# A graph attention layer: one chunk's loads issued among the table's stores, and one load moved to a later step

## The chip, the core and the metric

The program runs on one core of a Trainium2 chip. The core has five engines that run side by side and wait for each other through semaphores: TensorE (PE in the profile; PEld is its weight load), VectorE (DVE), ScalarE (ACT), GpSimd (POOL) and SyncE (SP). SP computes nothing here; it issues nearly all transfers between HBM and the on-chip memory, and 16 DMA engines carry them out. GpSimd issues the gathers, which fetch rows of HBM by a list of indices. The metric is the device time of one execution in microseconds (us), as the median of the runs.

## What is computed

The layer has 6,250 nodes and 100,000 edges that are sorted by their destination. With `h` the normalised node rows (128 numbers each, four heads of 32), the reference is, cut to what matters:

```python
h_src = (X @ W_src.T).reshape(n, H, D)
h_dst = (X @ W_dst.T).reshape(n, H, D)
e_src = einsum('nhd,hd->nh', h_src, attn_src)
e_dst = einsum('nhd,hd->nh', h_dst, attn_dst)
a  = edge_softmax(leaky_relu(e_src[src] + e_dst[dst]), dst, n)
h_neigh = segment_sum(a[:, :, None] * h_src[src], dst, n)
h_edge = (X_edge @ W_edge.T).reshape(-1, H, D)
e_edge = einsum('ehd,hd->eh', h_edge, attn_edge)
a2 = edge_softmax(leaky_relu(e_edge + e_dst[dst]), dst, n)
h_edge_agg = segment_sum(a2[:, :, None] * h_edge, dst, n)
# with h = relu(layernorm(x)) as X:
out = x + h_dst + h_neigh + h_edge_agg
```

`edge_softmax` is a softmax over the edges that share a destination.

## The kernel before, in words

**Node phase, about the first 49 us.** The nodes are taken as 49 tiles of 128 rows. They are read (L360), normalised, turned and projected by TensorE, and ScalarE copies the projected rows of 136 numbers (the 128 of `h_src`, and the two logit parts of four each) to `rows_out`, which lies in `hot_memory` (`node_rows`, L835). SP stores them to a `table` in HBM, four tiles to a store: thirteen stores at L413, the last of one tile, each after a wait for `node_rows`, which ScalarE counts. Behind the 49 node tiles come 24 raw tiles: for the first 24 edge tiles GpSimd gathers rows of `x` itself (L531), which then go through the same normalisation and projection straight into `rows`, so that they do not need the table.

**Edge phase.** The edges are 49 chunks of 16 tiles of 128 edges, 20 us apart. For a chunk SP loads the edge rows `xe` (1 MB), the destination runs `runs` (192 KB), the list of sources `idx` (8 KB, one for each chunk) and two small windows of the table. `xe`, `runs`, `rows` and `he` have three buffers each, so chunk c reuses those of chunk c-3. GpSimd gathers the table rows of the sources: one indirect DMA for each tile (L560). TensorE projects the edges, VectorE computes the softmax over the runs (L1168 to L1225) and the weighted messages `msg` (L1129 to L1133), and TensorE sums them by one-hot matrices. Chunk 0 and half of chunk 1 are the 24 raw tiles; GpSimd's own gathers from the table begin with tile 8 of chunk 1.

**What sets the order around the change.** Each engine runs its own list of instructions in the order in which it is written; there is no scheduler.

- GpSimd: raw gathers, six normalisations (L547), a wait until all fourteen stores to the table have landed (`table_out`; the fourteenth is a row block of zeros, L409), then the gathers. The first half of chunk c waits for the first half of the messages of chunk c-3, which frees the buffer `rows`, and each chunk waits for its `idx`.
- SP: the loads of `x` and of constants (L389 to L396, among them `line`, 392.5 KB), the table's stores, chunk 0's `xe` and `runs`, three `idx` loads (chunks 2, 3 and 4), then a wait for `table_out` and for the nine constant loads, the windows of chunk 0, and the loads of chunk 1. Then come the steps. Step 1 loads for chunk 3 and stores the sums `xn` (3.2 MB) twice, to `base` (L431) and to `out` (L432). Step 2 loads for chunk 4, reads back rows of `base` for chunks 0 to 2 (`base_rows`, L402), waits for `fill_out` and stores the first results (L441). Step 3 begins with `idx` of chunk 5 (L354).
- VectorE: at chunk 45 it runs `order_check`, which takes differences of `line` to test that the destinations are sorted. This is the only reader of `line`. `finish` (L1096, L1098) adds `base_rows` to a result; its first use, for chunk 0, stands in chunk 2.

Of the kernel before, what the change touches and what calls it, by code (L numbers as in the profile page):

```python
# [47 lines left out]
BUFS = 3  # L48
# [4 lines left out]
def gnn_program(nc, x, src_t, dst_t, dst_runs, half_marks, tile_marks, dst_line, edge, w_src, w_dst, w_edge,  # L53
# [18 lines left out]
    with ctx:  # L72
# [34 lines left out]
        line = sb("line", [P, tiles + 1], I32)  # L107
# [53 lines left out]
        def ht(t, n=1):  # L161
# [60 lines left out]
            hot_ready turned_ready turned_out proj_ready he_ready same_ready keep_ready chain  # L222
            z_ready zt_ready ends_ready across_in across_ready start_ready shifted_ready drop_ready
            weights_ready rescale_ready diag_ready factors_ready wt_ready msg_ready
            agg_done agg_out carried final_link half_result result_ready windows_out part_link part_ready quarter_ready
            any_fill any_in any_ids any_fetched any_turned any_z any_zt any_spread any_logits any_below any_exps
            any_msg any_agg any_new any_put any_step
            read_back0 read_back1 final_step sum_added out_ready out_done""".split()
# [118 lines left out]
        def _(sp):  # L347
# [39 lines left out]
                    sp.dma_start(window[:, q, s, 0, :], table[bass.ds(first, P), ROW:NROW]).then_inc(window_in[2 * q + s], 16)  # L387

            sp.dma_start(dst_sb[:, :], dst_t).then_inc(S["marks_in"], 16)  # L389
            sp.dma_start(line[:, :], dst_line).then_inc(S["marks_in"], 16)  # L390
            for k in range(3):
                sp.dma_start(hm_i[:, k, :], half_marks[k:k + 1, :].to_broadcast([P, halves])).then_inc(S["marks_in"], 16)
            for k in range(2):
# [16 lines left out]
            for b, some in enumerate(quad):  # L410
                sp.wait_ge(S["node_rows"], some[-1] + 1)
                part = bass.ds(some[0], len(some))
                sp.dma_start(table_tiles[:, part, :], rows_out[:, part, :]).then_inc(S["table_out"], 16)  # L413
            load(0, 0, 0)
            for c in range(BUFS + 2):
                if not raw_tiles(c):
                    load_idx(c, c % BUFS)
            sp.wait_ge(S["table_out"], 16 * (len(quad) + 1))
            sp.wait_ge(S["marks_in"], 16 * 9)
            load_windows(0, 0, 0)  # L420
            load(1, 0, 1)
            load_windows(1, 0, 1)
# [20 lines left out]
            def step(c, i, q):  # L443

                if isinstance(c, int) and c == 0:
                    return
                after = ahead(c, i, q, 2)
                if after:
                    hold(S["z_ready"], c)
                    hold(S["proj_ready"], c * len(packs))  # L450
                    if not (isinstance(c, int) and c < BUFS):
                        load_idx(after[0], after[2])
                    load(*after)
                    load_windows(*after)
                if isinstance(c, int) and c == 1:
                    store_base(fills[0])
                    sp.wait_ge(S["b_proj"], 2 * TILES // QUAD)
                    load_edges(2, 0, 2)
                    for some in fills[1:]:
                        store_base(some)  # L460
                    return
                if isinstance(c, int) and c == 2:
                    sp.wait_ge(S["base_out"], 16 * (len(fills) + 1))
                    for n in range(3):
                        load_base(n, 0, n)
                    sp.wait_ge(S["fill_out"], 16 * (len(fills) + 1))
                else:
                    hold(S["result_ready"], c - 2)
                    load_base(c, i, q)
                store_windows(c - 2)  # L470
# [457 lines left out]
        def _(v):  # L928
# [69 lines left out]

            def first_marks():

                v.wait_ge(S["marks_in"], 16 * 9)
                v.tensor_tensor(rel[:, :].rearrange("p (u t) -> p u t", t=HALF),
                                dst_sb[:, :].rearrange("p (u t) -> p u t", t=HALF),
                                bc(hm_i[:, 0, :], 2, HALF), ALU.subtract).then_inc(S["rel_ready"], 1)
                v.wait_ge(S["consts_done"], 10)
                v.wait_ge(S["rel_ready"], 1)
# [12 lines left out]

            def order_check():  # L1020

                v.tensor_tensor(line_steps[:, :], line[:, 1:tiles + 1], line[:, 0:tiles], ALU.subtract
                                ).then_inc(S["line_step"], 1)
                v.tensor_reduce(extremes[:, 1:2], rel[:, :], AX.X, ALU.min).then_inc(S["line_step"], 1)
# [387 lines left out]
```

## Time and profile before

| | before |
|---|---|
| median of 3 runs | 1017.7 us (1015.26 to 1018.24) |
| profiled execution, time | 1016.27 us |
| its span | 1014.4 us, so 1.9 us lie around it |
| PE busy | 894.2 us (88%) |
| DVE busy | 796.4 us (79%) |
| POOL busy | 747.4 us (74%) |
| ACT busy | 347.5 us (34%) |
| DMA, mean | 142 GB/s |

The busy time of an engine leaves out the moments between its instructions. POOL's 74% is nearly all gathers, and the time between two gathers is put down as "issue", which is time in which the engine waited for nothing that the profile shows. All times in rows are counted from the span's start. The rows on which the argument rests stand in a section of their own below.

### The profile page before, as it was taken

What the parts mean: (1) busy time and instruction counts of PE and PEld (TensorE: products, weight loads), DVE (VectorE), ACT (ScalarE), POOL (GpSimd) and SP (SyncE); (2) the same over time, 40 slices, a digit from 0 to 9 for tenths busy, and PEclk for the clock granted to TensorE, in tenths of its full rate; (3) what the DMA queues carried; (4) which work ended last, traced back from release to release, by engine and by line L of the source; (5) the groups of instructions that cost most, each with busy time, mean ns of one, the idle gap of its engine ahead of it and who ended that gap; (6) DMA issues with size and microseconds to landing.
All of it is one profiled execution on the core that took longest, in us unless ns stands there. A gap on an engine that the chain in (4) does not pass through costs nothing.

```text
span 1014.4 us, 21888 instructions
## 1 busy us (share of the span) xinstructions
PE 894.2 (88%) x5608; PEld 748.5 (74%) x5608; DVE 796.4 (79%) x2177; ACT 347.5 (34%) x793; POOL 747.4 (74%) x797
## 2 busy tenths in 40 slices
PE   5889899999999988888998899889898988898897
PEld 4787777787877777766776777677677867776686
DVE  7787788888888777867787777777677867777886
ACT  6942233343323323322342333233322322332231
POOL 6777777777777777777777777777777777777770
PEclk9999999999999999999999999999989999999999
DMA  9769454454544444543454454345444544444430
GB/s 260 235 187 323 140 160 133 122 170 117 168 122 135 154 118 125 165 117 115 133 157 116 117 155 135 115 120 161 126 115 127 164 117 117 141 149 115 119 77 20
DMA packets 116188, 143.67 MB, mean 142 GB/s; under 512 B 39872, under 2 KB 97104, under 8 KB 109888
## 3 DMA queue, kind: packets, MB, share of 16 engines
q1 hardware_dynamic: 90704, 88.99, 27.6%
q0 software_dynamic: 25024, 54.35, 20.8%
q8 instruction: 12, 0.20, 0.1%
q14 instruction: 16, 0.13, 0.0%
q10 hardware_dynamic: 432, 0.00, 0.0%
HBM read 126.80 MB, written 16.46 MB: 141 GB/s over the span
## 4 chain that ended last, share of the span: by engine, by line
POOL 50%; issue 19%; PE 16%; DVE 9%; SPq 2%; DMA 1%; ACT 1%; POOLq 0%; DVEq 0%; ACTq 0%
POOL rows L560 48%; PE proj_ps L657 6%; PE agg_ps L708 6%; POOL rows L531 2%; PE turn_ps L645 1%; SPq L432 1%; SPq L431 1%; PE agg_ps L718 1%; DVE msg L1133 1%; DVE msg L1130 1%; DVE wt_ps L1214 1%; DVE run_max L1215 1%; PE agg_ps L628 1%; DVE wt_ps L1181 1%; DVE run_max L1182 1%
## 5 line engine op out<-in xcount | busy, mean ns | idle before, releaser
L560 POOL DMA_INDIRECT rows<-table,idx x758 | 717.7, 947 | 232.0 <-issue 229.8
L708 PE MATMUL agg_ps<-msg,hot_memory 128*128 128x264 f32 x1564 | 412.9, 404 | 0.6 <-DVE xn L1269 0.6
L708 PEld LDWEIGHTS agg_ps<-msg,hot_memory 128*128 128x128 f32 x1564 | 291.5, 199 | 43.7 <-DVE xn L1269 0.8
L657 PE MATMUL proj_ps<-w_edge_t,xe 128*128 128x132 f32 x1564 | 271.2, 310 | 0.2 <-ACT turned L853 0.2
L657 PEld LDWEIGHTS proj_ps<-w_edge_t,xe 128*128 128x128 f32 x1564 | 239.9, 191 | 12.8 <-ACT turned L853 0.5
L853 ACT ACTIVATE turned<-turn_ps 128x512 bf16<-128x512 f32 x196 | 116.7, 596 | 352.2 <-PE turn_ps L645 343.7
L865 ACT ACTIVATE he<-proj_ps 128x432 f32<-128x432 f32 (+1 forms) x293 | 138.6, 490 | 104.4 <-PE proj_ps L658 104.3
L658 PE MATMUL proj_ps<-window,turned 128*128 128x12 bf16 x782 | 133.7, 171 | 0.0
L645 PE MATMUL turn_ps<-ident,hot_memory 128*128 128x128 f32 x782 | 126.2, 285 | 0.0
L1041 DVE TENSOR_TENSOR hot_memory<-wt_ps,rel 128x1024 f32<-128x1024 f32 x98 | 118.9, 1215 | 0.1
L1133 DVE TENSOR_TENSOR msg<-he,wt_ps 128x1024 f32<-128x1024 f32 (+1 forms) x100 | 118.8, 1188 | 0.0
L1130 DVE TENSOR_TENSOR msg<-rows,wt_ps 128x1024 f32<-128x1024 f32 (+1 forms) x100 | 118.5, 1185 | 0.0
L1168 DVE TENSOR_REDUCE scan_ps<-he 128x64 f32<-128x192 f32 x49 | 18.6, 379 | 107.3 <-DMA rows<-table,idx 87.8
L645 PEld LDWEIGHTS turn_ps<-ident,hot_memory 128*128 128x128 f32 x782 | 88.8, 144 | 10.3 <-issue 1.5
L890 ACT ACTIVATE agg_sb<-agg_ps 128x264 f32<-128x264 f32 x98 | 37.4, 382 | 141.9 <-PE agg_ps L718 141.9
L658 PEld LDWEIGHTS proj_ps<-window,turned 128*128 128x128 bf16 x782 | 76.5, 98 | 0.0
L671 PE MATMUL scan_ps<-ident,z 128*128 128x128 f32 x49 | 15.2, 310 | 47.2 <-DVE z L1173 47.2
L671 PEld LDWEIGHTS scan_ps<-ident,z 128*128 128x128 f32 x49 | 6.9, 141 | 61.9 <-DVE z L1173 60.5
L1129 DVE COPY msg<-wt_ps 128x64 f32<-128x64 f32 (+1 forms) x100 | 26.5, 265 | 30.9 <-PE wt_ps L693 30.3
L689 PEld LDWEIGHTS scan_ps<-rescale_diag,ones 8*128 8x128 f32 x98 | 14.5, 185 | 44.2 <-DVE rescale_diag L1225 42.0
L689 PE MATMUL scan_ps<-rescale_diag,ones 8*128 8x8 f32 x98 | 19.0, 264 | 24.6 <-DVE rescale_diag L1225 23.5
L677 PEld LDWEIGHTS scan_ps<-ends,group_sel 128*8 128x8 f32 x98 | 4.8, 87 | 45.1 <-DVE ends L1184 45.1
(137 smaller groups left out, 854.6 us busy)
## 6 DMA issues: line engine op xcount, KB each, us to landing
xe<-edge SPq DMA_DIRECT2D x49, 1024.0 KB
rows<-table,idx POOLq DMA_INDIRECT x758
runs<-dst_runs SPq DMA_DIRECT2D x49, 192.0 KB
base_rows<-base SPq DMA_DIRECT2D x98, 64.0 KB
out<-result SPq DMA_DIRECT2D x94, 64.0 KB
table<-hot_memory SPq DMA_DIRECT2D x12, 272.0 KB
base<-xn SPq DMA_DIRECT2D x3, 1024.0 KB, 10.6
out<-xn SPq DMA_DIRECT2D x3, 1024.0 KB
```

Of the source, the lines that this page charges most:

```text
L560: g_.indirect_dma_start(out=rows[0:held, q, t, :], out_offset=None, in_=table[:, :], in_offset=bass.IndirectOffsetOnAxis(ap=idx[0:held, id ...
L645: last = pe.transpose(turn_ps[m % 2][:, j * P:(j + 1) * P], hot[:, q, 4 * m + j, :], ident[:, :])
L657: pe.matmul(proj_ps[n % 2][:, o:o + ROW], xe[:, q, t, :], w_edge_t[:, :], start=True, stop=True)
L658: last = pe.matmul(proj_ps[n % 2][:, o + ROW:o + HROW], turned[:, t, :], high[:, q, t // HALF, :, :].rearrange("p a h -> p (a h)"), start= ...
L689: pe.matmul(scan_ps[:, P + 4 * TILES:P + 4 * TILES + G], ones8[:, :], rescale_diag[:, :], start=True, stop=True).then_inc(S["factors_ready ...
L708: pe.matmul(agg_ps[s][:, 0:G * GC], hot[:, q, t, :], msg[:, t, :, :].rearrange("p g k -> p (g k)"), start=(t == s * HALF), stop=False)
L853: act.activation(turned[:, 4 * m:4 * m + n, :], turn_ps[m % 2][:, 0:n * P].rearrange("p (a f) -> p a f", a=n), ACT.Copy).then_inc(S["turne ...
L865: act.activation(he[:, q, some[0]:some[-1] + 1, :], proj_ps[n % 2][:, 0:len(some) * HROW].rearrange("p (a f) -> p a f", f=HROW), ACT.Copy) ...
L890: act.activation(agg_sb[:, s, :], agg_ps[s][:, 0:G * GC], ACT.Copy).then_inc(S["agg_out"], 1)
L1041: v.tensor_tensor(hot[:, q, s * HALF:(s + 1) * HALF, :], bc(steps_ps, 1, HALF), bc(rel[:, bass.ds((2 * c + s) * HALF, HALF)], 2, P), ALU.i ...
L1130: v.tensor_tensor(msg[:, a:b, 0:HEADS, 0:DH], rows[:, q, a:b, 0:P].rearrange("p t (h k) -> p t h k", k=DH), w[:, :, 0:HEADS, :].to_broadca ...
L1133: return v.tensor_tensor(msg[:, a:b, HEADS:G, 0:DH], he[:, q, a:b, 0:P].rearrange("p t (h k) -> p t h k", k=DH), w[:, :, HEADS:G, :].to_br ...
```

## The change

Three things are edited.

1. The load of `line` leaves the constants in front of the table's stores. It is issued in step 2, after the wait for `fill_out`, and has a semaphore of its own, `line_in`, for which VectorE waits at the head of `order_check`. The two waits for the constants count eight loads and not nine.
2. The loads `xe` and `runs` of chunk 0 and the `idx` loads of chunks 2, 3 and 4 are issued after the eighth of the thirteen stores to the table, and not after the thirteenth.
3. Nothing else moves; no engine but SP has another order of instructions, and VectorE has one wait more.

```diff
             sp.dma_start(dst_sb[:, :], dst_t).then_inc(S["marks_in"], 16)
-            sp.dma_start(line[:, :], dst_line).then_inc(S["marks_in"], 16)
...
                 sp.dma_start(table_tiles[:, part, :], rows_out[:, part, :]).then_inc(S["table_out"], 16)
-            load(0, 0, 0)
-            for c in range(BUFS + 2):
-                if not raw_tiles(c):
-                    load_idx(c, c % BUFS)
+                if b == len(quad) - 6:
+                    load(0, 0, 0)
+                    for c in range(BUFS + 2):
+                        if not raw_tiles(c):
+                            load_idx(c, c % BUFS)
             sp.wait_ge(S["table_out"], 16 * (len(quad) + 1))
-            sp.wait_ge(S["marks_in"], 16 * 9)
+            sp.wait_ge(S["marks_in"], 16 * 8)
             load_windows(0, 0, 0)
...
                     for n in range(3):
                         load_base(n, 0, n)
                     sp.wait_ge(S["fill_out"], 16 * (len(fills) + 1))
+                    sp.dma_start(line[:, :], dst_line).then_inc(S["line_in"], 16)
...
             def first_marks():
 
-                v.wait_ge(S["marks_in"], 16 * 9)
+                v.wait_ge(S["marks_in"], 16 * 8)
...
             def order_check():
 
+                v.wait_ge(S["line_in"], 16)
                 v.tensor_tensor(line_steps[:, :], line[:, 1:tiles + 1], line[:, 0:tiles], ALU.subtract
```

`len(quad)` is 13, so `b` is 7 there. The order of SP's instructions around the table's stores (`hot_memory` holds the projected rows, `hm_i` the marks that the windows are addressed by), before:

```order
L389 DMA dst_sb<-dst_t 128x784
L390 DMA line<-dst_line 128x785
L392 DMA hm_i<-half_marks 128x98 x3
...
L413 DMA table<-hot_memory 128x4x136 x12
L413 DMA table<-hot_memory 128x136
L373 DMA xe<-edge 128x2048
L377 DMA runs<-dst_runs 128x384
L354 DMA idx<-src_t 128x16 x3
L386 TENSOR_LOAD hm_i
```

and after:

```order
L389 DMA dst_sb<-dst_t 128x784
L391 DMA hm_i<-half_marks 128x98 x3
...
L412 DMA table<-hot_memory 128x4x136 x8
L373 DMA xe<-edge 128x2048
L377 DMA runs<-dst_runs 128x384
L354 DMA idx<-src_t 128x16 x3
L412 DMA table<-hot_memory 128x4x136 x4
L412 DMA table<-hot_memory 128x136
L386 TENSOR_LOAD hm_i
```

Five loads now stand ahead of the last five stores, and nothing stands between the last store and the read of `hm_i` that follows the wait for the table.

The second place is SP's step 2, from the last of the six `base_rows` loads to the head of step 3, before:

```order
L402 DMA base_rows<-base 128x128
L439 TENSOR_LOAD hm_i
L439 ISA x2
L441 ISA
L441 DMA out<-result 128x128
...
L354 DMA idx<-src_t 128x16
```

and after:

```order
L401 DMA base_rows<-base 128x128
L467 DMA line<-dst_line 128x785
L439 TENSOR_LOAD hm_i
L439 ISA x2
L441 ISA
L441 DMA out<-result 128x128
...
L354 DMA idx<-src_t 128x16
```

One transfer of 392.5 KB now stands behind the `base_rows` loads and ahead of the first stores of results and of the `idx` load of chunk 5.

## Rows read from the trace of the kernel before

**Rows 1.** The page, parts 4 and 5: the chain's shares, and the gathers.

```profile
POOL 50%; issue 19%; PE 16%; DVE 9%; SPq 2%; DMA 1%; ACT 1%; POOLq 0%; DVEq 0%; ACTq 0%
...
L560 POOL DMA_INDIRECT rows<-table,idx x758 | 717.7, 947 | 232.0 <-issue 229.8
```

**Rows 2.** Timeline of POOL, 35 to 135 us: start, duration, what, [idle before, releaser].

```profile
35.53 4.76 POOL L547 TENSOR_SCALAR normal<-rows,moments,spread 128x128 f32<-128x128 f32 x6
41.30 1.03 POOL L560 DMA_INDIRECT rows<-table,idx  x1 [1.01 <-DMA table<-hot_memory]
...
50.48 2.27 POOL L560 DMA_INDIRECT rows<-table,idx  x1 [0.30 <-issue]
...
92.99 0.94 POOL L560 DMA_INDIRECT rows<-table,idx  x1 [0.30 <-issue]
...
113.25 0.94 POOL L560 DMA_INDIRECT rows<-table,idx  x1 [0.59 <-issue]
```

**Rows 3.** Timeline of DVE, 90 to 93 us.

```profile
90.94 1.21 DVE L1133 TENSOR_TENSOR msg<-he,wt_ps 128x1024 f32<-128x1024 f32 x1
```

**Rows 4.** Timeline of DVE, 100 to 116 us.

```profile
105.14 0.43 DVE L1096 TENSOR_TENSOR wt_ps<-base_rows,wt_ps 128x256 f32<-128x256 f32 x1 [2.03 <-DMA base_rows<-base]
...
111.26 1.22 DVE L1133 TENSOR_TENSOR msg<-he,wt_ps 128x1024 f32<-128x1024 f32 x1
```

**Rows 5.** The chain that ended last, 74 to 114 us: start, duration, what.

```profile
76.77 5.56 SPq L432
...
100.83 4.28 DMA base_rows<-base
```

**Rows 6.** The chain that ended last, 700 to 960 us.

```profile
931.77 2.53 DMA rows<-table,idx
```

**Rows 7.** Timeline of SP's transfer issues, 0 to 110 us.

```profile
39.29 0.43 SPq L373 DMA_DIRECT2D xe<-edge  x1
...
40.24 1.61 SPq L354 DMA_DIRECT2D idx<-src_t  x3
...
109.48 0.35 SPq L354 DMA_DIRECT2D idx<-src_t  x1
```

**Rows 8.** Timeline of SP in narrow stretches: the eighth and the thirteenth store.

```profile
30.55 0.37 SPq L413 DMA_DIRECT2D table<-hot_memory  x1
...
38.90 0.35 SPq L413 DMA_DIRECT2D table<-hot_memory  x1
```

**Rows 9.** Busy time by stretch; the last three columns are PEclk, DMA share, GB/s.

```profile
31.00:39.00 8.00, 5.59 (x42) 4.61 (x40) 6.49 (x44) 7.22 (x22) 7.04 (x9) 1.00 0.76 216
39.00:40.00 1.00, 1.00 (x9) 1.00 (x10) 0.96 (x9) 0.79 (x3) 1.00 (x2) 1.00 0.20 63
40.00:44.00 4.00, 3.81 (x32) 3.43 (x31) 1.24 (x5) 3.93 (x12) 2.38 (x4) 1.00 0.83 277
...
84.00:88.00 4.00, 3.98 (x23) 3.34 (x24) 2.35 (x8) 1.20 (x2) 2.83 (x4) 1.00 1.14 359
...
106.00:108.00 2.00, 0.38 (x2) 0.00 (x0) 1.86 (x7) 0.00 (x0) 1.39 (x3) 1.00 0.42 113
```

**Rows 10.** Timeline of DVE, 44 to 54 us.

```profile
47.97 0.20 DVE L1065 TENSOR_TENSOR window<-window 128x8 f32<-128x8 f32 x1
...
51.66 0.96 DVE L1016 TENSOR_SCALAR tile_keep<-tile_keep 8x1568 f32<-8x1568 f32 x1
```

**Rows 11.** Line L531, the raw gathers, with their time to landing.

```profile
L531 POOL DMA_INDIRECT rows<-x,idx x24: 940/944/1174, 5.3 to 34.5; - x24
...
DMA to landing us min/median/max: 2.5/3.3/3.5
```

**Rows 12.** Timeline of DVE, 31 to 45 us.

```profile
38.39 0.86 DVE L950 BATCH_NORM_STATS2 bn<-rows 128x6 f32<-128x128 f32 x4
```

**Rows 13.** Line L354, the three index loads of 39 to 43 us.

```profile
DMA to landing us min/median/max: 5.0/5.0/5.0
```

**Rows 14.** Line L354, the index load at 147 us.

```profile
DMA to landing us min/median/max: 1.7/1.7/1.7
```

More of the change, by code:

```diff
@@ L224, in gnn_program @@
             weights_ready rescale_ready diag_ready factors_ready wt_ready msg_ready
-            agg_done agg_out carried final_link half_result result_ready windows_out part_link part_ready quarter_ready
+            agg_done agg_out carried final_link half_result result_ready windows_out part_link part_ready line_in quarter_ready
             any_fill any_in any_ids any_fetched any_turned any_z any_zt any_spread any_logits any_below any_exps
```

## The prediction, made before the changed kernel ran

> **What bounds the kernel now.** I read the page first. The chain that ended last gives POOL 50% and "issue" 19%, and the group of 758 gathers has a mean of 947 ns with 229.8 us of issue between them [rows 1]. That is 717.7 + 229.8 = 947.5 us, or 1.25 us for each gather, in a span of 1014.4 us: from the first gather on, GpSimd does nothing else. The page cannot say whether anything ever holds it up, so I went through its timeline gather by gather. The first begins at 41.30 [rows 2], and the longer intervals among the 757 are soon listed. The gather at 50.48 took 2.27 us and not 0.94, which is 1.33 more. The seven before it took 50.48 - 41.30 = 9.18 us for 8.75 us of pace, 0.43 more. And the first gather of chunk 5, at 113.25, has 0.59 us ahead of it instead of 0.30, 0.29 more. That is 2.05 us in all; after 113.25 only remainders of a tenth are left. The chain near the end goes from a gather's landing (931.77, 2.53 us) into VectorE [rows 6]: the last four chunks are computed from there at VectorE's and TensorE's own pace. So the end is the start of chunk 5 on GpSimd plus a stretch of 1014.4 - 113.25 = 901.1 us that the change does not touch. A microsecond counts only if it moves that start.
>
> Two paths arrive at this start. One is GpSimd's own, 16 gathers of chunk 4 from 92.99 on: 92.99 + 16 x 1.248 = 112.96. The other is the buffer: chunk 5 reuses that of chunk 2, whose first messages end at 111.26 + 1.22 = 112.48 [rows 4], 0.77 before the gather. At chunk 4 the same sum is 90.94 + 1.21 = 92.15 [rows 3] against 92.99 [rows 2], 0.84, with no idle time added. So a gather follows its message after some 0.77, and the message path ends last, by 0.29 at chunk 5, and is level to 0.07 at chunk 4. What the message path hangs on is read from the chain between 74 and 114 us: SP's transfers of `xn`, one of which holds the queue for 5.56 us, then the landing of `base_rows` after 4.28 us [rows 5], for which VectorE sat idle for 2.03 us [rows 4]. That path starts from VectorE's and TensorE's work on chunk 0 and from the raw tiles, not from the table.
>
> The profiled execution took 1016.27 us, 1.9 more than its span and 1.4 less than the median of 1017.7. A measurement of this kernel can tell about 0.3%, 3 us, from no change.
>
> **The change, part by part.**
>
> *The load of `line` goes from the front.* It frees one issue of SP, 0.43 us by that of `xe` [rows 7], and 402 KB of transfers. The stores behind it wait for ScalarE's copies: from the eighth at 30.55 to the thirteenth at 38.90 [rows 8] they come every 1.67 us and take 0.37 each to issue, so SP is not what they wait for. I count 0. If part of the 402 KB still stood in the queue when the raw gathers ran, those would land up to 402 / 277 = 1.5 us earlier; GpSimd, which paces them, would not issue them earlier.
>
> *Five loads go among the stores.* SP's side first. They took from 39.29 to 40.24 + 1.61 = 41.85 [rows 7], 2.56 us. Put behind the eighth store they run from 30.97 to 33.53, so the ninth store, due near 32.2, is issued 1.3 us late; the tenth is due near 33.9, and from there on all are on time. So SP costs nothing at the end of the stores. The transfers do. They are 1024 + 192 + 24 KB, 1.27 MB. From 40 to 44 us, where they ran before, the DMA engines were busy for 0.83 x 4 = 3.3 us and moved 277 x 4 = 1.11 MB [rows 9], 0.33 MB for each busy us, so they are worth 3.8 us. From 31.5 to 38.9 the share was 0.76 [rows 9]: 7.4 x 0.24 = 1.8 us were idle, and since shares of 1.14 occur [rows 9], up to 7.4 x 0.34 = 2.5 may be had. So 1.3 to 2.0 us of work stand ahead of the last store when it is issued at 38.90. In 39 to 40 the engines were busy for 0.20 us only [rows 9], so that store itself began near 39.7 before; now it begins between 40.2 and 40.9. The table is complete 0.5 to 1.2 us later. I take 0.9. As bounds: nothing absorbed is +3.8; and if GpSimd's 1.01 us after the normalisations (they end at 35.53 + 4.76 = 40.29 [rows 2]) was a wait for a store slowed by `xe` right behind it, the best is 1.01 - 0.30 = -0.7.
>
> That loads wait behind each other in SP's queue is shown here by the three index loads of 8 KB: issued right behind 1.2 MB, they landed after 5.0 us [rows 13], where one at 147 us took 1.7 [rows 14].
> The Trainium skill (DMA: Bandwidth & Descriptors, Queues, rings and completion order) says that SP owns one ring on each of the DMA engines, that descriptors are consumed in ring order, and that an engine takes turns between rings. It speaks against this edit: the last five stores share the ring of the 1 MB load, GpSimd's gathers do not. The sum by it is the one above; by a free mixing of all transfers the last store would be about on time. The trace agrees with it on the index loads.
>
> *What a later first gather costs.* GpSimd would start at 42.2. Its eighth gather would begin at 51.4 and not at 50.48. In before that gather ended at 52.75, 0.13 us after VectorE's `tile_keep` operation, which ran from 51.66 to 52.62 [rows 10]. If this operation is what held it, then the eighth gather begins at 51.4 in the new order, is held until the same 52.75, and the ninth starts at 53.05 as before: a delay of up to 1.3 us vanishes there. If instead the crowd of transfers held it (chunk 0's and chunk 1's edges, both in flight at 40 to 49 us), half of that crowd is gone and the stall shrinks, by up to 1.33 + 0.43: GpSimd is then 0.9 - 1.8 = -0.9 us, early. At chunk 5 both come to the same, because the message path holds the start at 113.25: the first has 0.29 us to spare, the second 1.2. Bounds of this term at chunk 5: 0, and +0.6 if nothing is absorbed (0.9 - 0.29). I take 0, since the end of the stall fits the end of the operation to 0.13 us.
> The Trainium skill (SBUF — State Buffer, A bandwidth-pool intuition that's wrong) says that GpSimd cannot write a gather's descriptors while VectorE holds the port that the two share, and is blocked until VectorE's operation has ended plus some 115 ns. By it the stall stays where it is and swallows the delay; by the crowd of transfers it goes. The trace agrees with its figure (0.13 us).
>
> *Nothing then stands between the last store and the windows.* SP was at 41.85 when it came to its wait, and the table was complete before 41.30, so windows and `xe` of chunk 1 would gain 0.6 us, less the 0.9 of a later table: about 0. VectorE took the windows at 47.97 with no idle time ahead [rows 10], 6.1 us after SP was free, and an index load that stood behind 1.2 MB needed 5.0 [rows 13]; so an earlier window gains nothing, and one 0.3 us later costs nothing.
>
> *`line` in step 2.* SP issues it after the six `base_rows` loads, so the landing that VectorE waits for is not behind it. Queued behind it are two stores of results and the index load of chunk 5, issued at 109.48 [rows 7]: all some 0.48 us later. The stores' next reader is a whole chunk later. The index load is needed by GpSimd for 112.96. With 1.7 us to landing it is there at 111.2, now 111.7; in that stretch the share of DMA is 0.42 [rows 9], and `line` takes 402 / 277 = 1.5 us of it from about 106 on (`base_rows` was used at 105.14 [rows 4]), so it is through before 109.96. Cost 0. With the 5.0 us of [rows 13] it would have come at 114.5 in before, which the gather at 113.25 excludes; the latest landing that fits before is 113.0, which gives 113.4 with the issue alone and 114.9 if the whole of `line` stood ahead. So 0 to +1.7.
>
> *The wait in `order_check`.* It stands in chunk 45, some 840 us after the load: one satisfied wait, under 0.1 us.
>
> **Sum.** 0 (front) + 0 (start of the edge phase, after the absorption) + 0 (step 2) + at most 0.1. The profiled execution would again take 1016.3 us, and the median 1017.8 us. The mechanism's own range, from the terms, is -0.3 to +1.7.
>
> **Rivals.**
>
> *The table is late in full.* The edge load is not absorbed, because the stores pass in the gaps of ScalarE's copies and the raw gathers take the rest. The first gather comes 3.8 us later. It decides once GpSimd's delay at 53 us is over 0.29 + what the stall swallows. With the stall swallowing nothing: 3.8 - 0.3 = +3.5, 1021.3; with 1.3 swallowed, +2.2. For it: one ring, stores behind loads [rows 13]. Against: a quarter of that stretch is idle [rows 9]. Chance 0.07.
>
> *The raw gathers are starved.* The last is issued at 34.5 and lands after at most 3.5 [rows 11], at 38.0; VectorE reads the last four at 38.39 [rows 12]. Over 0.4 us of delay moves the whole node phase and with it the message path. A delay by the idle-free 3.3 busy us of the edge load, less 0.4, is at most +2.9; 1 is likelier, since that load is through near 36: 1018.8. Chance 0.06.
>
> *Index load 5 late by `line`.* +1 at half its bound, 1018.8. Chance 0.04.
>
> *The early phase really gets shorter.* All hold-ups of GpSimd go, 1.01 - 0.30 + 1.33 + 0.43 + 0.29 = 2.8, and the message path moves up with it because the queue drains sooner: 1015.0, and with a tenth here and there the 3 us could be reached. Against: the message path is set at 76 to 105 us by 7 MB in one queue, to which the change adds and takes nothing. Chance 0.05.
>
> *The change does nothing for anyone*, since no consumer waits for what it brings forward: that is my forecast, 0.78.
>
> **How the numbers follow.** Forecast 0.78 at 1017.8. Faster by over 0.3% only with the early phase shortened in full: 0.04. Slower by over 0.3% with the table late in full or two delays together: 0.07. Same: 0.89. The range goes from 1015.4 (the shortened phase in most of its size, and the lowest of the runs shown) to 1019.9 (a late table with part of it swallowed).
>
> **What would show it.** Right: in the changed profile the first gather of L561 starts at 41.8 to 42.6; the eighth is long and ends near 52.75; the ninth starts near 53.05; chunk 5 starts within 0.3 us of 113.25, behind the same message. The three index loads land long after their issue. Wrong: a first gather before 41.0; a VectorE operation on the last raw rows later than 38.8; chunk 5 held by its index load; or a start of `base_rows` other than 100 to 101 us, which would mean that the message path depends on the front after all.

## The result, and the profile after

| | before | after |
|---|---|---|
| median, 10 runs each | 1015.79 us | 1019.28 us (1018.37 to 1020.93) |
| ratio, 95% interval | | 1.0028 [1.0018, 1.0037] |
| profiled execution, time and span | 1016.27, 1014.4 | 1019.48, 1017.6 |

By the ratio and its interval the change costs some 2.8 us (1.8 to 3.8), 0.28%; the two medians of the table lie 3.5 us apart. I had forecast no change; the bound from which I call a change slower, 0.3%, lies just above the ratio and inside its interval. A second pair of measurements gave 1.0027 [1.0016, 1.0038].

Read first in the changed kernel is GpSimd's timeline (start, duration, what, [idle before, releaser]), since the end follows from it:

```profile
35.65 4.70 POOL L548 TENSOR_SCALAR normal<-rows,moments,spread 128x128 f32<-128x128 f32 x6
43.33 1.03 POOL L561 DMA_INDIRECT rows<-table,idx  x1 [2.98 <-DMA table<-hot_memory]
...
51.45 2.27 POOL L561 DMA_INDIRECT rows<-table,idx  x1 [0.30 <-issue]
54.02 0.94 POOL L561 DMA_INDIRECT rows<-table,idx  x1 [0.30 <-issue]
55.27 0.95 POOL L561 DMA_INDIRECT rows<-table,idx  x1 [0.31 <-issue]
...
95.30 0.94 POOL L561 DMA_INDIRECT rows<-table,idx  x1 [0.30 <-issue]
...
115.30 0.95 POOL L561 DMA_INDIRECT rows<-table,idx  x1 [0.30 <-issue]
```

Against [rows 2]: the normalisations end at 40.35 as before, but the first gather waits 2.98 us for the table and starts 2.03 us late. A gather of 2.27 us is there again, but it is the seventh and not the eighth. So the ninth gather, the first of chunk 2, starts at 55.27, where it was 53.05, and chunk 5 starts at 115.30, where it was 113.25: 2.05 us late. There is no extra idle time ahead of that gather now; GpSimd's own pace decides.

The same timeline for VectorE:

```profile
40.40 0.87 DVE L951 BATCH_NORM_STATS2 bn<-rows 128x6 f32<-128x128 f32 x4 [1.86 <-DMA rows<-x,idx]
...
52.64 0.96 DVE L1017 TENSOR_SCALAR tile_keep<-tile_keep 8x1568 f32<-8x1568 f32 x1
...
106.00 0.43 DVE L1098 TENSOR_TENSOR wt_ps<-base_rows,wt_ps 128x256 f32<-128x256 f32 x1 [1.83 <-DMA base_rows<-base]
111.63 1.22 DVE L1135 TENSOR_TENSOR msg<-he,wt_ps 128x1024 f32<-128x1024 f32 x1
```

VectorE now waits 1.86 us for the last raw rows, which it had at 38.39 without a wait [rows 12]. The `tile_keep` operation moves from 51.66 [rows 10] to 52.64. (In another profile of the untouched kernel, r_before below, it starts at 52.45 with no such wait, so this lateness alone is no sign of the change.) The messages that chunk 5 needs end at 112.85 (before 112.48 [rows 4]), 2.45 us ahead of their gather.

The transfers, by stretch (the last three columns are PEclk, DMA share, GB/s), against [rows 9], and the raw gathers' time to landing against [rows 11]:

```profile
31.00:39.00 8.00, 5.12 (x39) 4.29 (x37) 5.61 (x37) 6.53 (x21) 7.04 (x9) 1.00 0.99 293
39.00:40.00 1.00, 0.95 (x9) 0.98 (x10) 0.00 (x0) 0.79 (x3) 1.00 (x2) 1.00 1.18 312
40.00:44.00 4.00, 3.30 (x28) 2.91 (x27) 2.43 (x14) 3.15 (x9) 1.02 (x2) 1.00 0.40 92
...
DMA to landing us min/median/max: 3.4/5.8/6.5
```

The share from 31 to 39 us rose from 0.76 to 0.99, that is 1.8 us of work taken in, and from 39 to 40 it rose from 0.20 to 1.18. By the share the engines were full to the end of the stores. The raw gathers landed after 5.8 us in the median and not 3.3, but these medians take in gathers from 5.3 us on, long before the change acts, and the untouched kernel had 4.9 in its second profile. The ones to compare are those issued between 32 and 34.4 us: 5.9 to 6.0 us to landing here and 6.2 to 6.4 in r_after, against 3.0 to 3.5 in r_before.

SP's issues in the front and in step 2, against [rows 7]:

```profile
30.33 0.51 SPq L373 DMA_DIRECT2D xe<-edge  x1
...
33.29 6.00 SPq L412 DMA_DIRECT2D table<-hot_memory  x5
43.51 1.51 SPq L387 DMA_DIRECT2D window<-table  x2
...
106.44 0.43 SPq L467 DMA_DIRECT2D line<-dst_line  x1
107.68 3.47 SPq L441 DMA_DIRECT2D out<-result  x2
111.68 0.35 SPq L354 DMA_DIRECT2D idx<-src_t  x1
```

The thirteenth store is issued by 39.29, as before (39.25); only its landing is late. In step 2 the index load of chunk 5 went out 2.2 us later (109.48 to 111.68), not 0.48. Of this, 0.87 us are a first result store that starts later (107.68 against 106.81), and 1.33 us are the issue of the two stores, which took 3.47 us and not 2.14.

### The profile page after: what moved, and what is told of

It is laid out like the page before. It is cut to its first block, busy times and chain, and to the rows that moved or that the text cites. A ratio compares the mean times of both kernels' runs of the same rounds, so it can differ in the third digit from the quotient of the medians.

```text
span 1017.6 us, 21888 instructions
## 1 busy us (share of the span) xinstructions
PE 892.6 (88%) x5608; PEld 747.6 (73%) x5608; DVE 796.8 (78%) x2177; ACT 348.0 (34%) x793; POOL 749.0 (74%) x797
## 4 chain that ended last, share of the span: by engine, by line
POOL 53%; issue 20%; PE 13%; DVE 8%; SPq 3%; DMA 2%; ACT 1%; POOLq 0%; DVEq 0%; ACTq 0%
POOL rows L561 53%; PE proj_ps L658 4%; PE agg_ps L709 4%; SPq L432 1%; PE turn_ps L608 1%; PE proj_ps L619 1%; PE turn_ps L646 1%; SPq L431 1%; PE agg_ps L619 1%; PE agg_ps L629 1%; DVE msg L1135 1%; DMA rows<-x,idx 1%; DVE wt_ps L1216 0%; DVE run_max L1217 0%; PE agg_ps L719 0%
```

## The experiments

All were measured beside the kernel before; the ratios are against it. First the edits of the change apart.

**e1_line**, the first edit alone:

```diff
-                if b == len(quad) - 6:
-                    load(0, 0, 0)
...
+            load(0, 0, 0)
+            for c in range(BUFS + 2):
+                if not raw_tiles(c):
+                    load_idx(c, c % BUFS)
```

(against the changed kernel). 

> Only the first edit: line is loaded in step 2, the five loads stay behind the thirteenth store. Theory (the five loads among the stores are what costs, by delaying the table's last store in SP's queue): the first gather starts at 41.3 as in before, chunk 5 starts within 0.3 us of 113.25 unless its index load is late, time within 0.5 us of before. Rival (line in step 2 costs by itself: in the changed kernel the two result stores took 3.47 us to issue and not 2.14, and the index load of chunk 5 went out at 111.68 and not at 109.48): GpSimd, which here is 2 us ahead of the changed kernel, meets a late index load at chunk 5 and loses 1 to 2.5 us there.

Measured: 0.9996 [0.9985, 1.0007]. First gather at 41.67. GpSimd's row for chunk 5, and VectorE's for `base_rows` in the same profile:

```profile
115.04 0.95 POOL L560 DMA_INDIRECT rows<-table,idx  x1 [1.52 <-DVE msg L1134]
...
107.42 0.43 DVE L1097 TENSOR_TENSOR wt_ps<-base_rows,wt_ps 128x256 f32<-128x256 f32 x1 [3.46 <-DMA base_rows<-base]
```

The time says that the move of `line` costs nothing measurable. The profiled execution (1018.82 us, the longest of this kernel's runs) shows a loss at chunk 5 of the size that the rival named. The row gives it to late messages, behind `base_rows`, which are issued ahead of `line`; r_before below shows the same wait without the edit. But the index load of chunk 5 went out at 112.34 here, 2.70 us ahead of the gather, and in two profiles below the gather comes 2.8 us behind it. So it may have been as late as the messages, and the profile does not settle whether `line` has a part.

**e2_loads**, the second edit alone, against the kernel before:

```diff
-            load(0, 0, 0)
-            for c in range(BUFS + 2):
...
+                if b == len(quad) - 6:
+                    load(0, 0, 0)
+                    for c in range(BUFS + 2):
```

> Only the second edit: the five loads stand behind the eighth store, line stays in front. Theory: the whole loss is here; the first gather starts at 43.3 (2.0 us late) or a little later, because 402 KB more stand in the queue earlier; the last raw rows are late for VectorE as in the changed kernel (1.86 us of idle time there); chunk 5 starts at 115.3; time +2 to +3 us. Rival (line's move makes half of the loss): the first gather at 43.3 but the time only +1 to +1.5 us.

Measured: 1.0021 [1.0012, 1.0031], some 2.2 us, so most or all of the loss, as the theory has it.

```profile
44.48 1.03 POOL L561 DMA_INDIRECT rows<-table,idx  x1 [4.32 <-DMA table<-hot_memory]
...
116.70 0.94 POOL L561 DMA_INDIRECT rows<-table,idx  x1 [0.30 <-issue]
```

The first gather is 3.18 us later than in before's profile, and VectorE waited 1.62 us for the last raw rows. That `line` in front makes it later than the changed kernel's 43.33 is not shown: the second profile of the changed kernel had 44.10.

**e3_idx**, of the five loads only the three small ones early:

```diff
+                if b == len(quad) - 6:
+                    for c in range(BUFS + 2):
+                        if not raw_tiles(c):
+                            load_idx(c, c % BUFS)
             load(0, 0, 0)
```

> Of the second edit only the three index loads (24 KB) go behind the eighth store; the edges and runs of chunk 0 stay behind the thirteenth, line stays in front. Theory (the delay is bytes in one queue): 24 KB are worth under 0.4 us of transfers, which the idle share takes in; first gather at 41.3, time within 0.3 us of before. Rival (the loss comes from SP issuing in between, or from any foreign transfer among the stores): first gather late by 0.5 us or more.

Measured: 1.0005 [0.9995, 1.0015], first gather at 41.11, chunk 5 at 113.28. As expected: foreign issues among the stores cost nothing by themselves. What is left is the 1.2 MB of edges and runs.

**e5_fourth**, the loads behind the fourth store:

```diff
-                if b == len(quad) - 6:
+                if b == len(quad) - 10:
```

> The changed kernel with its five loads behind the fourth store instead of the eighth. Theory (the 1.27 MB needs the gaps between the stores to drain, 3.8 busy us against a quarter of the time idle): four more gaps, some 7 us more, so that the last store is on time: first gather between 41.3 and 42.0, VectorE does not wait for the last raw rows, time within 0.7 us of before. Rival (the transfers of this phase are limited as a whole, so bytes put in anywhere delay the last store): first gather at 43.3 again, time +2.5 to +3.5 us.

Measured: 1.0003 [0.9995, 1.0012], first gather at 41.27. The place decides: four gaps more between stores and the same bytes cost nothing that can be measured. From 31 to 39 us the engines had a share of 0.98, as in the changed kernel, but from 39 to 40 only 0.22 and not 1.18: what counts is what is left over when the last store is issued. One point was missed: VectorE did wait for the last raw rows, 0.38 us, and its `tile_keep` operation started at 52.96, the latest of all profiles, in a kernel that is level with before. (Chunk 5 was at 115.26 in this profile, released by its index load after 1.36 us; see below.)

**e4_front**, edges and runs of chunk 0 ahead of all stores, the index loads back behind the thirteenth:

```diff
+            load(0, 0, 0)
             for k in range(3):
                 sp.dma_start(hm_i[:, k, :], half_marks[k:k + 1, :].to_broadcast([P, halves])).then_inc(S["marks_in"], 16)
...
-                if b == len(quad) - 6:
-                    load(0, 0, 0)
...
```

> The changed kernel with edges and runs of chunk 0 issued ahead of all of the table's stores, in line's old place; the index loads stay behind the thirteenth store, line in step 2. Theory (the load costs only what is left of it when the last store and the last raw gathers come): 25 us are enough, first gather at 41.1 to 41.6, no wait of VectorE for the last raw rows, time within 0.7 us of before. Rival (early raw gathers and stores are pushed back for good, since ScalarE and VectorE wait for them): the whole node phase ends 1 to 2 us later.

Measured: 1.0004 [0.9993, 1.0015], first gather at 41.22, last raw rows at 38.32 without a wait. As the theory has it.

**e12_half**, 512 KB of the edges behind the eighth store and 512 KB behind the thirteenth:

```diff
                 if b == len(quad) - 6:
-                    load(0, 0, 0)
+                    sp.dma_start(xe[:, 0, 0:HALF, :], ...).then_inc(S["half_in"], 16)
+                    load_runs(0, 0, 0)
...
+            sp.dma_start(xe[:, 0, HALF:TILES, :], ...).then_inc(x_in[0], 16)
```

> The changed kernel with half of chunk 0's edges (512 KB) behind the eighth store and the other half behind the thirteenth. Theory A (bytes left over at the last store, as in my sum): 0.73 MB are 2.2 us of transfers against 1.8 to 2.5 that fit, first gather at 41.3 to 41.9. Since the seventh or eighth gather is held until VectorE's tile_keep operation has ended, such a delay is taken in by the hold or costs one whole gather of 1.25 us, nothing between. So chunk 5 at 113.3 or at 114.5, time 0 to +1.2 us. Rival B (any load ahead of the last stores costs in proportion, as 2.05 us for 1.27 MB): first gather at 42.5, chunk 5 at 114.4.

Measured: 1.0013 [1.0003, 1.0024].

```profile
42.74 1.03 POOL L565 DMA_INDIRECT rows<-table,idx  x1 [2.65 <-DMA table<-hot_memory]
...
50.55 1.49 POOL L565 DMA_INDIRECT rows<-table,idx  x1 [0.31 <-issue]
52.35 1.30 POOL L565 DMA_INDIRECT rows<-table,idx  x1 [0.30 <-issue]
```

The first gather at 42.74 (+1.4) and chunk 5 at 114.10 are the rival's numbers. My way of counting, bytes less idle time, falls: 0.75 MB (728 KB) cost 1.4 us at the first gather, where my count allowed 0.4, and 1.27 MB cost 2.0 to 2.7. That is 1.9 us for a MB here and 1.6 to 2.1 there, which fits a price in proportion; two sizes do not prove one. Chunk 2 started at 53.96, 0.9 us late, and so neither 0 nor a whole gather: "nothing between" falls too.

**e8_ring**, the 1 MB of edges issued from ScalarE's queue:

```diff
                 if b:
                     node_rows(b - 1)
+                if b - 1 == len(quad) - 6:
+                    act.dma_start(xe[:, 0, :, :], ...).then_inc(x_in[0], 16)
```

> The changed kernel, with the 1 MB of chunk 0's edges issued from ScalarE's queue at the same point (behind its copies for the eighth store); runs and the three index loads stay on SP among the stores. Theory (the last stores stand behind the edges in SP's own queue, in order): with the edges in another queue the two are taken in turns, the last store waits for part of them at most, first gather at 41.3 to 42.3. Rival (the DMA engines as a whole are full in this stretch, whoever issues): first gather at 43.3 again. In both the raw gathers compete with the edges, so VectorE may still wait for the last raw rows by up to 2 us.

Measured: 1.0017 [1.0006, 1.0027].

```profile
42.77 1.03 POOL L561 DMA_INDIRECT rows<-table,idx  x1 [2.70 <-DMA table<-hot_memory]
49.12 3.37 POOL L561 DMA_INDIRECT rows<-table,idx  x1 [0.30 <-issue]
...
38.90 0.87 DVE L954 BATCH_NORM_STATS2 bn<-rows 128x6 f32<-128x128 f32 x4 [0.65 <-DMA rows<-x,idx]
```

The first gather came 0.6 to 1.3 us earlier than in the changed kernel's two profiles, but 1.47 later than in before. So the order in one queue is a part of the delay at most; half or more stays when another queue carries the edges. The engines' share was 1.05 from 31 to 39 us and 1.22 from 39 to 40, so transfers were still left over when the last store was issued; what they cost each other is not separated further. Neither theory had it right.

**e6_before_stt** and **e7_after_stt**, the hold of a gather by VectorE's `tile_keep` operation:

```diff
-                v.tensor_scalar(tile_keep[:, :, :], tile_keep[:, :, :], -0.5, 2 * BIG, ALU.add, ALU.mult
+                v.scalar_tensor_tensor(out=tile_keep[:, :, :], in0=tile_keep[:, :, :], scalar=-0.5,
+                                       in1=bc(big_tile[:, :], 2, tiles), op0=ALU.add, op1=ALU.mult
...
```

(`big_tile` is a new constant, set once at the start.)

> The kernel before, with the tile_keep operation of VectorE (L1016, tensor by scalar, 8x1568) written as one of two tensors (scalar_tensor_tensor with a broadcast constant). Theory (that operation holds GpSimd's eighth gather until it ends, 52.62 against 52.75): no gather takes over 1.5 us there, the ninth gather starts near 51.7 and not 53.05. The end does not follow: chunk 5 still waits for chunk 2's messages, so its first gather moves by 0.4 us at most if the messages are as in before (112.5), and the time stays within 0.5 us. Rival A (the gather is held by the crowd of transfers): the long gather stays. Rival B (GpSimd alone bounds the kernel): 1.3 us faster.

> The changed kernel with the same edit of the tile_keep operation. Theory (in the changed kernel GpSimd is behind its messages, with 1.3 to 1.7 us to spare at chunks 4 and 5): the long gather goes, the ninth gather starts near 53.9 and not 55.27, and here the end follows by 1 to 1.3 us until the messages hold it, so some +1.5 us against before and not +2.8. Rival (the messages bound the changed kernel too): no gain from it.

Measured: 1.0003 [0.9994, 1.0012] and 1.0025 [1.0014, 1.0035]. The edit did not do what it was made for:

```profile
50.51 1.79 POOL L561 DMA_INDIRECT rows<-table,idx  x1 [0.30 <-issue]
52.60 1.68 POOL L561 DMA_INDIRECT rows<-table,idx  x1 [0.30 <-issue]
...
51.69 1.77 DVE L1018 SCALAR_TENSOR_TENSOR tile_keep<-tile_keep,big_tile 8x1568 f32<-8x1568 f32 x1
```

In place of one hold of 1.33 us there are two of 0.85 and 0.74, more in sum, in both kernels. What the edit shows is that the holds change with this operation's form; what GpSimd waits for is not settled, and the question whether 1.3 us less would reach the end stays untested.

**e9_base**, the `base_rows` of chunks 0 and 1 loaded ahead of chunk 4's 1.2 MB in step 2:

```diff
                 after = ahead(c, i, q, 2)
+                if isinstance(c, int) and c == 2:
+                    sp.wait_ge(S["base_out"], 16 * (len(fills) + 1))
+                    for n in range(2):
+                        load_base(n, 0, n)
                 if after:
...
-                    for n in range(3):
-                        load_base(n, 0, n)
+                    load_base(2, 0, 2)
```

> The kernel before, with the base_rows loads of chunks 0 and 1 issued in step 2 ahead of chunk 4's edges, runs and windows, and not behind them. Theory (the messages of chunk 2 hang on base_rows, which stand behind 1.2 MB of chunk 4's loads): VectorE's 2 us of idle time for base_rows go, chunk 2's first messages end near 110.5 to 111.5 and not 112.5 to 114.3, chunk 5's first gather comes at GpSimd's own pace (112.96 in before), 0.3 us earlier than in before's profile and up to 2 us earlier than in executions where the messages were late; time -0.3 to -1.5 us. Rival (the messages hang on something else in front, such as the stores of xn): VectorE waits elsewhere and chunk 5 does not move.

Measured: 1.0010 [1.0001, 1.0019].

```profile
104.06 0.39 DVE L1098 TENSOR_TENSOR wt_ps<-base_rows,wt_ps 128x256 f32<-128x256 f32 x1
109.65 1.21 DVE L1135 TENSOR_TENSOR msg<-he,wt_ps 128x1024 f32<-128x1024 f32 x1
...
115.06 0.94 POOL L562 DMA_INDIRECT rows<-table,idx  x1 [1.39 <-DVE msg L1135]
```

This was to be faster by 0.3 to 1.5 us; it is 1.0 us slower (0.1 to 1.9). VectorE's wait for `base_rows` is gone and the messages end at 110.86, the earliest of all, yet chunk 5 starts at 115.06. The releaser that the row names had been done for 4.2 us, so it was another, most likely the index load of chunk 5, which was issued at 112.29 here, 2.8 us ahead. In e5_fourth the same load went out at 112.43 and the gather came 2.8 us behind it, with the load named as the releaser. So a third path arrives at chunk 5, the index load, here without any move of `line`.

**r_before** and **r_after**, both kernels once more. 

> The kernel before once more, with a profile of its own. Two profiles of kernels that leave the table's stores alone had chunk 5's first gather at 115.0 us, behind late messages of chunk 2 (114.3) or a late index load, and not at 113.25. If that is chance of the execution, this profile may show either; if line in step 2 causes it, the gather is at 113.0 to 113.4 again. Time: same.

> The changed kernel once more. Theory (GpSimd is 2 us late from its first gathers on and nothing else bounds it): first gather at 43 to 44, chunk 5 at 115.2 to 115.4 with its messages over 1 us earlier than needed, time +2 to +3 us against before. The stretch behind chunk 5's first gather took 877.2 us in the first profile and 875.4 to 876.3 in others; if that is chance it falls back under 876.5 here.

Measured: 0.9995 [0.9986, 1.0004] and 1.0027 [1.0016, 1.0038]. GpSimd's rows for chunks 2 and 5 and VectorE's for `tile_keep` and `base_rows` in r_before:

```profile
53.04 1.30 POOL L560 DMA_INDIRECT rows<-table,idx  x1 [0.30 <-issue]
...
114.64 0.94 POOL L560 DMA_INDIRECT rows<-table,idx  x1 [1.40 <-DVE msg L1133]
...
52.45 1.08 DVE L1016 TENSOR_SCALAR tile_keep<-tile_keep 8x1568 f32<-8x1568 f32 x1
...
106.67 0.43 DVE L1096 TENSOR_TENSOR wt_ps<-base_rows,wt_ps 128x256 f32<-128x256 f32 x1 [2.97 <-DMA base_rows<-base]
```

and in r_after GpSimd's first gather, its held one and chunk 5's, and VectorE's last raw rows and `tile_keep`:

```profile
44.10 1.03 POOL L561 DMA_INDIRECT rows<-table,idx  x1 [3.89 <-DMA table<-hot_memory]
50.44 3.33 POOL L561 DMA_INDIRECT rows<-table,idx  x1 [0.30 <-issue]
...
116.71 0.95 POOL L561 DMA_INDIRECT rows<-table,idx  x1 [0.30 <-issue]
...
40.50 0.88 DVE L951 BATCH_NORM_STATS2 bn<-rows 128x6 f32<-128x128 f32 x4 [2.10 <-DMA rows<-x,idx]
...
52.68 0.96 DVE L1017 TENSOR_SCALAR tile_keep<-tile_keep 8x1568 f32<-8x1568 f32 x1
```

Late messages occur in the untouched kernel too, so the wait at chunk 5 is a matter of the execution. Within this pair chunk 5 is 2.07 us apart (114.64, 116.71). That this equals the 2.05 of the first pair is chance: at chunk 2 this pair is 3.53 us apart (53.04, 56.57), and r_before then lost 0.36 in its stretched gather and 1.10 to its late messages. The index load of chunk 5 went out at 111.05 in r_before and at 111.10 in r_after, so its lateness in the first pair is not shown to come from `line` either.

The stretch from chunk 5's first gather to the start of the last gather took 877.2 us again in r_after, where I expected less than 876.5. Over all fourteen profiles it runs from 875.3 to 878.1, and the longest is e4_front's, whose time is that of before; e2_loads, e7_after_stt and e8_ring, late as well, have 876.1 to 876.4. It looks like scatter, but both profiles of the changed kernel are on its long side (before 875.9, r_before 876.5), and no run settles this.

The profiles side by side, from the timelines of each (us; "held until" is the end of the last stretched gather before 56 us; "chunk 2" and "chunk 5" are their first gathers; in e5_fourth, e6_before_stt, e9_base and r_before the last stretched gather is chunk 2's own first). Each row is one execution:

| kernel | first gather | held until | chunk 2 | messages for chunk 5 | chunk 5 |
|---|---|---|---|---|---|
| before | 41.30 | 52.75 | 53.05 | 112.48 | 113.25 |
| r_before | 41.43 | 54.34 | 53.04 | 113.86 | 114.64 |
| e1_line | 41.67 | 53.58 | 53.88 | 114.27 | 115.04 |
| e3_idx | 41.11 | 53.05 | 53.36 | 112.07 | 113.28 |
| e4_front | 41.22 | 52.68 | 52.99 | 113.03 | 113.80 |
| e5_fourth | 41.27 | 54.05 | 51.78 | 114.18 | 115.26 |
| e6_before_stt | 41.32 | 54.28 | 52.60 | 112.08 | 113.26 |
| e9_base | 41.11 | 53.78 | 51.52 | 110.86 | 115.06 |
| e12_half | 42.74 | 53.65 | 53.96 | 112.97 | 114.10 |
| after | 43.33 | 53.72 | 55.27 | 112.85 | 115.30 |
| r_after | 44.10 | 53.77 | 56.57 | 112.35 | 116.71 |
| e2_loads | 44.48 | 53.97 | 56.77 | 114.28 | 116.70 |
| e7_after_stt | 43.86 | 54.81 | 56.35 | 113.10 | 116.29 |
| e8_ring | 42.77 | 52.49 | 55.30 | 112.36 | 115.32 |

The eight profiles with a first gather before 42 have a mean start of chunk 5 of 114.2; the five from `after` down have 116.1, and none of them waits there.

## Why the prediction came out as it did

**The bound was right.** The end is chunk 5's start plus a stretch that no edit of the change names, and two paths arrive at that start (three, as it turned out). The spans of the first pair of profiles are 3.2 us apart: 2.05 stand at chunk 5 and 1.27 in the gathers behind it (less 0.12 after the last one). In the second pair, 3.6 apart, it is 2.07, 0.79 and another 0.74 behind the last gather. So about 2 of the 2.8 us measured are accounted for; whether what lies behind chunk 5 is scatter or belongs to the change stays open.

**The term "the table is complete 0.5 to 1.2 us later" was mis-sized.** I took 0.9; the first gather came 2.03 and 2.67 us later (1.47 even with the edges in another queue). The work, 3.8 us, and the idle time that it filled, 1.8 us, were about right: the share rose by 0.23 over 8 us. That work left over at the last store is what delays it was right too (e5_fourth). What was wrong was to take the rest after the subtraction for the whole delay. Raw gathers issued in the stretch took some 6 us to land and not 3.0 to 3.5, and half the edges cost 1.4 us where my count gave at most 0.4. A slip in the sum does not save it: shares of 1.14 over 0.76 leave room for 7.4 x 0.38 = 2.8 us and not 2.5, which would have made the delay smaller still. And the start of the last store near 39.7 was read from a share of 0.20 alone; r_before, with its first gather at 41.43, has 0.85 in the same microsecond.

**The raw rows were a rival, and the wait that it named came.** I gave the starved raw gathers 0.06 and a point of decision of 0.4 us, from [rows 11] and [rows 12]. VectorE lost 1.86 us to them, and in all five other profiles with 0.7 MB or more behind the eighth store it waited for them too (0.65 to 2.10 us). In the first pair this reaches the `tile_keep` operation (51.66 to 52.64): ScalarE, which in before began its next two normalisations at 40.93, waited 0.78 us for VectorE's `spread` and began them at 41.88. But the operation is not late by this alone. In r_before it starts at 52.45 because ScalarE waited for TensorE at that place, in r_after at 52.68, and in e8_ring at 51.41 in spite of the wait. That the starved gathers cost anything at the end is therefore not shown.

**The step that failed is the absorption.** I let the held gather swallow the delay, since it ends at a time that VectorE sets: 52.75. The end of the hold was read rightly. In 10 of the 12 profiles with the original operation the held gather ends 0.12 or 0.13 us after it, in `after` at 53.72 against 53.60; in r_before and e12_half the last stretched gather ends 0.81 us after it. But two things undid the absorption. VectorE's operation was itself 1 us late in this profile. And a late GpSimd has fewer gathers behind it when the hold comes: seven begun by then and not eight in `after`, six in r_after, e2_loads and e8_ring. Each one fewer is 1.25 us. So chunk 2 starts at the operation's end, plus 0.42, plus 1.25 for each missing gather: 53.60 + 0.42 + 1.25 = 55.27 in `after`, and 53.64 + 0.43 + 2.50 = 56.57 in r_after, as measured. Against 53.05 that is 2.22 us, of which by this count 0.97 us are the later end of the operation and 1.25 the missing gather. Only e12_half falls between: 1.44 us late at its first gather, 0.91 at chunk 2. From the first gather to chunk 2 before took 11.75 us, and the five late profiles 11.94 to 12.53: nothing was swallowed. The extra 0.29 us that before loses ahead of chunk 5 takes its part, GpSimd was 0.12 us slower over the 60 us between in `after`, and 2.05 remain.

The Trainium skill (SBUF — State Buffer, A bandwidth-pool intuition that's wrong) gives the end of such a hold as some 115 ns behind VectorE's operation, and the traces agree with 0.12 to 0.13 us. They do not show its cause. Another form of the operation stretched two gathers, and the stretch begins before the operation does: at the pace of 0.94 us the gather of 50.48 would have ended at 51.42 and that of r_after at 51.38, while the operation began at 51.66 and 52.68. What holds a gather until then is open.

**Step 2 was wrong in size and right in effect.** The index load of chunk 5 went out 2.2 us later, not 0.48. The second result store waits for the first to land, which now stands behind `line`: with `line` in step 2 the two took 2.3 to 3.6 us to issue, without it 2.1 to 2.6. So my 0.48, the issue of `line` alone, left out a term of up to some 1.3 us. The rest of the 2.2 is the later start of the first result store, and that varies without the change: it started at 106.81 in before and at 108.33 in r_before, and the index load went out at 111.05 there and at 111.83 in e2_loads, neither with `line` in step 2. In the changed kernel GpSimd comes later still, and nothing waits for the load. But in e5_fourth the load itself is the last to arrive, and in e9_base most likely: the gather starts 2.8 us behind its issue, where I had counted 1.7 to the landing, from [rows 14].

**The numbers.** The measured 1019.28 us lies in the range, near its upper end, and that is in part luck. I had set the range around 1017.7, the median of three runs of before, from 2.3 below to 2.2 above; beside the ten runs of the result, before has 1015.79, and the loss of 2.8 us is more than the 2.2 that I had allowed. "Same" with 0.89 and the rival "the table is late in full" (+2.2 to +3.5) with 0.07 were the wrong way round: what happened has the size of that rival, with a first gather 2.0 to 2.7 us late and not its 3.8, and none of it swallowed.

**A version faster than before was not found.** The best of those tried are level with it.

## What to carry to other kernels

When a load is moved ahead of the transfers that the bound engine waits for, idle time of the DMA engines does not make it free: here 1.3 MB behind the eighth of thirteen stores cost 2 us or more at the first gather, and behind the fourth, or ahead of all, nothing that could be measured. Price such a move by every transfer in the stretch that something waits for, and look for a consumer that gains; here none did. Before letting a stall swallow a delay, ask whether the end of the stall moves too, and how much work will be left to do behind it. And take a second profile of both kernels: two readings of the first pair, the late VectorE operation and the late index load, look like effects of the change and turn up in the second profile of the untouched kernel.

## What the runs showed of the hardware that I had not expected

- Gathers of 64 KB from HBM, issued between 32 and 34.4 us, landed after 3.0 to 3.5 us at a DMA share of 0.73 from 31 to 39 us (r_before), and after 5.9 to 6.0 at 0.99 (`after`) and 6.2 to 6.4 at 0.95 (r_after). The share alone does not set it: in e5_fourth they took 4.0 to 4.2 at 0.98.
- With 1 MB of the load in the queue of another engine the first gather was 1.47 us late and not 2.0 to 2.7.
- Around a 0.96 us operation of VectorE on 8 partitions a gather of 0.94 us was stretched to 2.27, and in two profiles to over 3.3 us; it ended 0.12 to 0.13 us behind the operation, but its stretch had begun before the operation did.
- TensorE's granted clock was 1.00 (its 2.4 GHz level) from 31 to 44 us in ten of the fourteen profiles. From 39 to 40 it was 0.50 (the 1.2 GHz level) in e1_line and e2_loads, and 0.57 and 0.77, means of both levels, in e9_base and e5_fourth; from 40 to 44 it was 0.63 to 0.90 in these four. TensorE had been busy for 5.0 to 5.8 of the 8 us before, and for 5.1 to 6.5 in the others. VectorE's `tile_keep` operation came late in all four (52.50 to 52.96), but also at a clock of 1.00 (52.64 in `after`, 52.45 in r_before), so the lower clock alone does not explain it.
